# Attention and retention in one block: sixteen retention projections inside the last batch's second walk, its row sums on GpSimd

**Profile.** One profiled execution on the slowest core, in us unless ns is written; L12 is line 12 of the kernel. 1 busy time (PEld: TensorE's weight loads), 2 busy tenths in 40 slices (PEclk: granted clock), 3 DMA queues, 4 the chain that ended last, 5 costly groups with the idle time before them and its releaser, 6 DMA issues. The chain is left out here.

```text
span 1959.7 us, 41215 instructions
## 1 busy us (share of the span) xinstructions
PE 1884.3 (96%) x17348; PEld 1442.9 (74%) x17348; DVE 1134.3 (58%) x2164; ACT 788.2 (40%) x1309; POOL 829.4 (42%) x656
## 2 busy tenths in 40 slices
PE   7999999999999999999999999879869999899998
PEld 6777777777677677677677677758647788799997
DVE  4536556557556556656656657754684353455555
ACT  3224444344344344344344343541234241366654
POOL 2116677667677668677678665030000000100003
PEclk9999999999999999999999999989989999899999
DMA  6132122122121122121222210120022202699994
GB/s 212 55 91 71 34 76 71 39 82 71 39 77 61 50 82 61 50 76 50 61 66 66 74 47 23 51 69 22 2 78 95 97 1 90 265 410 368 360 364 148
DMA packets 107960, 201.02 MB, mean 103 GB/s; under 512 B 9376, under 2 KB 46688, under 8 KB 102672
## 3 DMA queue, kind: packets, MB, share of 16 engines
q1 hardware_dynamic: 106320, 194.18, 29.2%
q0 software_dynamic: 1472, 4.40, 0.7%
HBM read 184.38 MB, written 14.18 MB: 101 GB/s over the span
## 5 line engine op out<-in xcount | busy, mean ns | idle before, releaser
L306 POOL TENSOR_TENSOR arena<-arena,probT 128x512 f32<-128x512 f32 x392 | 502.1, 1281 | 231.5 <-ACT probT L358 207.3
L461 DVE TENSOR_REDUCE negm<-bank 128x1 f32<-128x512 f32 x512 | 326.9, 685 | 182.0 <-PE bank L620 177.6
L442 DVE TENSOR_TENSOR probT<-bank,arena 128x512 f32<-128x512 f32 (+1 forms) x512 | 291.3, 616 | 209.9 <-PE bank L632 209.9
L358 ACT ACTIVATE probT<-probT 128x1024 f32<-128x1024 f32 x256 | 271.1, 1059 | 227.7 <-DVE probT L442 214.9
L352 ACT ACTIVATE arena<-bank 128x512 f32<-128x512 f32 x128 | 76.4, 597 | 474.6 <-PE bank L595 474.5
L282 POOL TENSOR_TENSOR h_lo<-ctx_raw,h_hi 128x512 fp32r<-128x512 f32 x124 | 160.6, 1295 | 173.4 <-ACT h_hi L335 168.6
L650 PEld LDWEIGHTS bank<-probT,arena 128*32 128x32 f32 x4096 | 104.0, 109 | 93.7 <-ACT probT L358 93.1
L595 PE MATMUL bank<-h_hi,w_hi 128*128 128x512 f32 x512 | 152.7, 420 | 11.3 <-ACT h_hi L335 11.3
L632 PEld LDWEIGHTS bank<-q,k 32*128 32x128 f32 x4096 | 126.0, 186 | 46.4 <-issue 44.1
L595 PE MATMUL bank<-w_hi,h_hi 128*128 128x512 f32 x512 | 152.3, 419 | 0.0
L632 PE MATMUL bank<-q,k 32*128 32x128 f32 x4096 | 150.2, 283 | 0.5 <-DVE probT L442 0.5
(11 more groups left out here) (266 smaller groups left out, 2761.7 us busy)
## 6 DMA issues: line engine op xcount, KB each, us to landing
arena<-w SPq DMA_DIRECT2D x10, 4096.0 KB, 14.6
w_sb<-w SPq DMA_DIRECT2D x40, 1024.0 KB, 7.5
x_res<-bias_table SPq DMA_DIRECT2D x64, 512.0 KB, 5.0
ctx_raw<-ctxT SPq DMA_DIRECT2D x124, 256.0 KB, 3.2
slots<-arena SPq DMA_DIRECT2D x17, 256.0 KB, 3.0
arena<-down SPq DMA_DIRECT2D x11, 256.0 KB, 2.7
b_sb<-b SPq DMA_DIRECT2D x10, 256.0 KB, 7.2
arena<-slots SPq DMA_DIRECT2D x10, 256.0 KB, 6.1
```

The source lines that it names most:

```text
L306: pool.tensor_tensor(total[:, g], total[:, g], part, ALU.add).then_inc(add_step, 1)
L358: act.activation(pT[:, u % 2, j:j + 2], pT[:, u % 2, j:j + 2], ACT.Exp).then_inc(exp_done, 1)
L442: dve.tensor_tensor(pT[:, u % 2, j, i0:], sc[:, i0:], shift[:, g, j].unsqueeze(1).broadcast_to([P, ST - i0, T]), ALU.add).then_inc(shifted, 1)
L461: dve.tensor_reduce(negm[:, c, h:h + 1], sc[:], AX.X, ALU.max, negate=True).then_inc(max_done, 1)
```

**Timings so far.**

- median time: 1963.48 us (1962.46 to 1963.66)
- span of the profiled execution: 1959.7 us
- PE busy: 1884.3 us (96%)
- DVE busy: 1134.3 us (58%)
- ACT busy: 788.2 us (40%)
- POOL busy: 829.4 us (42%)
- PE busy in 1220 to 1280 us (second walk of the last batch): 50.3 of 60 us
- PE busy in 1280 to 1300 us, granted clock: 11.8 of 20 us, 0.73
- PE busy in 1300 to 1420 us: 110.4 of 120 us
- PE busy in 1420 to 1460 us: 26.4 of 40 us

**Computes.**

```python
# cross attention, 16 heads of 32
q = shape(layernorm(x) @ wq); k = shape(ctx @ wk); v = shape(ctx @ wv)
weights = softmax(einsum('bhtd,bhsd->bhts', q, k) + bias)
x = x + merge(einsum('bhts,bhsd->bhtd', weights, v)) @ wo
# retention
h = rmsnorm(layernorm(x), ln1_w)
q, k, v = (h @ Wq.T), (h @ Wk.T), (h @ Wv.T); g = sigmoid(h @ Wg.T)
S = sigmoid(gamma) * S + k_t v_t ; y_t = q_t S          # over the 128 rows, as decayed scores
y = group_norm(y) * gn_w + gn_b
z = layernorm(x) + (g * y) @ Wo.T
x = x + ...                                              # then a gated MLP, then a routed MLP of 8 experts
```

**Change tried.** The two phases become one block. The last batch's second walk gets one retention projection job per step on TensorE (16 of the 32 jobs), its row sums move from TensorE's ones matmuls to GpSimd's adds, as in the other batches, and the splitting of four weight matrices, the norms of batches 0 to 6 and the decay table go into the steps before and inside the walk. The projection's results are copied out by ScalarE instead of VectorE. After the walk the decayed scores and mixing of batches 0 to 3 stand between jobs 16 to 19, the group norm is done for four batches at a time, and further jobs stand between its steps. The low parts of the last three weight matrices, the normed rows and the last addition to the residual go to GpSimd. New buffers lie in space that attention has finished with.

```diff
 RING_BANKS = 5
 LAG = C * G
 LAST_T = B * C * G
-LAST_U = LAST_T - C * G
+HALF = B // 2
+LAST = B - 1
 STEPS = LAST_T + LAG + 1
 SHIFT_STEP = LAG - 2
 TOTAL_STEP = 2 * LAG - G + 1
 Q_STEP = STD_STEP + 2
...
+ITEMS = (("Wk", 0), ("Wq", 1), ("Wv", 0), ("Wg", 1), ("Wk", 2), ("Wq", 0), ("Wo", 0))
+JOBS = ([(0, g, 0) for g in range(G)] + [(1, g, 0) for g in range(G)] + [(2, b, 0) for b in range(HALF)]
+        + [(3, g, 0) for g in range(G)] + [(2, b, 1) for b in range(HALF)] + [(4, g, 1) for g in range(G)]
+        + [(5, g, 1) for g in range(G)] + [(3, g, 1) for g in range(G)])
+TAIL_JOBS = 4 * G
+SPLIT_AT = {LAST_T - 1: [(0, c) for c in range(DC)]}
+SPLIT_AT |= {LAST_T + t0 + c // 2: [(i, c), (i, c + 1)] for i, t0 in ((1, 2), (2, 6), (3, 8)) for c in (0, 2)}
 
...
+        kT = [by_group(v_slot(2)), by_group(v_slot(1))]
+        qT = [by_group(slot(k[:, 0])), by_group(v_slot(0))]
+        v_ret = [slot(k[:, i]).rearrange("p (b d) -> p b d", b=HALF) for i in (1, 3)]
+        gT = [by_group(slot(k[:, 2])), by_group(slot(k[:, 0]))]
+        yT = [by_group(arena[:, 14336:16384]), by_group(slot(k[:, 1]))]
...
+        item_raw = [x_res[:, 0:4], x_res[:, 0:4], x_res[:, 0:4], late, z[:, 0:4], z[:, 4:8], z[:, 4:8]]
+        item_w = [(w_hi[:, s], w_lo[:, s]) if s < 2 else (ctx_hi[:, 0], ctx_lo[:, 0]) for _, s in ITEMS]
+
+        def job_bank(n):
+
+            return bank[6] if n < TAIL_JOBS or n % 2 else bank[4]
...
-                    u = t - LAG
-                    if 0 <= u < LAST_U:
-                        add_up(u)
-                pool.wait_ge(moments, MOMENTS_DONE[0] + 2)
-                for b in range(B - 1):
-                    pool.tensor_scalar(normal[:, b, :], x_res[:, b, :], r_mv[:, b, 0:1], r_small[:, 6, b:b + 1],
-                                       ALU.subtract, ALU.mult).then_inc(normed, 1)
+                    if 0 <= t - LAG < LAST_T:
+                        add_up(t - LAG)
+                item_low(4)
+                pool.wait_ge(res_in[0], 32)
+                pool.wait_ge(item_lo, 5 * DC)
+                pool.wait_ge(front, FRONT_SCALES[0])
+                for b in range(HALF):
+                    base(b)
+                item_low(5)
+                for b in range(HALF):
+                    gate_lo(b)
+                item_low(6)
+                pool.wait_ge(item_lo, 7 * DC)
+                pool.wait_ge(front, FRONT_SCALES[2])
+                for b in range(HALF, B):
+                    base(b)
+                for b in range(B):
+                    pool.wait_ge(o_out, b + 1)
+                    pool.tensor_tensor(x_res[:, b, :], x_res[:, b, :], z[:, b, :], ALU.add)
 
             @block.scalar
             def _(act):
...
+                def keep_job(n):
+                    item, g, f = JOBS[n]
+                    act.wait_ge(proj_mm, n + 1)
+                    if n == 0:
+                        act.wait_ge(o_mm, C * G * LAST)
+                    elif n in (4, 8, 12, 16):
+                        act.wait_ge(st_mm, HG * (LAST_T - LAG + n))
+                    elif n == 20:
+                        act.wait_ge(o_mm, LAST_T)
+                    elif n == 28:
+                        act.wait_ge(sc_mm, HALF)
+                    src = job_bank(n)[:]
+                    if item == 2:
+                        act.activation(v_ret[f][:, g, :], src, ACT.Copy).then_inc(proj_out, 1)
+                    else:
+                        dst = (kT, qT, None, gT, kT, qT)[item][f][:, g]
+                        act.activation(dst, src.rearrange("p (b t) -> p b t", b=HALF),
+                                       ACT.Sigmoid if n >= 28 else ACT.Copy).then_inc(proj_out, 1)
+
+                def keep_y(b):
...
                         dve.wait_ge(o_mm, u - 1)
-                        if u - 2 < LAST_U:
-                            dve.wait_ge(add_step, adds_done(u - 2))
+                        dve.wait_ge(add_step, adds_done(u - 2))
...
+                    if 0 <= t - MOMENT_STEP < 2:
+                        moment(2 * (t - MOMENT_STEP))
+                        moment(2 * (t - MOMENT_STEP) + 1)
+                    if t == ROOT_STEP:
+                        scales(0)
+                    if t == ROOT_STEP + 1:
+                        dve.wait_ge(front, FRONT_SCALES[0])
+                        for b in range(HALF):
+                            normal(b)
+                    for i, c in SPLIT_AT.get(t, ()):
...
+                for g in range(G):
+                    invert(LAST * G + g)
+                divide(LAST)
+                dve.wait_ge(decay_step, 4)
+                weigh(0)
+                residual(LAST)
+                dve.wait_ge(x_done, B)
+                dve.bn_stats(stats[:, LAST, :], x_res[:, LAST, :]).then_inc(front, 1)
+                dve.wait_ge(front, FRONT_MOMENTS[2] - 1)
+                dve.bn_aggr(r_mv[:, LAST, :], stats[:, LAST, :]).then_inc(front, 1)
+                weigh(1)
+                scales(2)
+                dve.wait_ge(front, FRONT_SCALES[2])
+                normal(LAST)
+                pair_stats(0)
+                weigh(2)
+                low_h(LAST)
+                pair_stats(1)
+                weigh(3)
+                pair_stats(2)
+                pair_stats(3)
+                spreads(0)
+                factors(0)
+                for b in range(HALF):
+                    gate(b)
+                weigh(4)
+                weigh(5)
+                pair_stats(4)
+                weigh(6)
+                pair_stats(5)
+                weigh(7)
+                pair_stats(6)
+                pair_stats(7)
+                spreads(1)
+                keep(0)
+                factors(1)
+                gate(4)
+                gate(5)
+                gate_lo(4)
+                keep(1)
+                gate(6)
+                gate_lo(5)
+                keep(2)
+                gate(7)
+                gate_lo(6)
+                keep(3)
+                gate_lo(7)
+                for b in range(HALF, B):
+                    keep(b)
...
                                            v[:, m % (C + 1), i, h * DH:(h + 1) * DH], pT[:, u % 2, j, i, :],
                                            start=(c == 0 and g == 0 and i == 0),
                                            stop=(c == C - 1 and g == G - 1 and i == ST - 1))
-                    if u >= LAST_U:
-
-                        if u == LAST_U:
-                            pe.wait_ge(kv_out, 2 * LAST_T)
-                        for i in range(ST):
-                            for j in range(HG):
-                                mm = pe.matmul(kv_bank[j * DH:(j + 1) * DH, g * T:(g + 1) * T], ones[:],
-                                               pT[:, u % 2, j, i, :], start=(c == 0 and g == 0 and i == 0),
-                                               stop=(c == C - 1 and g == G - 1 and i == ST - 1))
                     mm.then_inc(o_mm, 1)
...
+                def job(n):
+
+                    item, g, f = JOBS[n]
+                    if n in (0, 4, 8, 12, 20, 24):
+                        pe.wait_ge(item_lo, DC * (item + 1))
+                    if n == 0:
+                        pe.wait_ge(h_lo_done, HALF)
+                        pe.wait_ge(kv_out, 2 * LAST_T)
+                    elif n < TAIL_JOBS or n == TAIL_JOBS + 1:
+                        pe.wait_ge(proj_out, min(n, TAIL_JOBS))
+                    elif n == TAIL_JOBS:
+                        pe.wait_ge(shifted, HG * LAST_T)
+                    else:
+                        pe.wait_ge(proj_out, n - 1)
+                    if n == TAIL_JOBS:
+                        pe.wait_ge(h_lo_done, LAST)
+                    if n == 19:
+                        pe.wait_ge(h_lo_done, B)
+                    hi, lo = item_w[item]
+                    for i, (hs, ws) in enumerate(((h_hi, hi), (h_hi, lo), (h_lo, hi))):
+                        for c in range(DC):
+                            if item == 2:
+                                lhs, rhs = hs[:, f, c, g, :], ws[:, c, :]
+                            else:
+                                lhs, rhs = ws[:, c, g * P:(g + 1) * P], hs[:, f, c]
+                            mm = pe.matmul(job_bank(n)[:], lhs, rhs, start=(c == 0 and i == 0), stop=(c == DC - 1 and i == 2))
+                    mm.then_inc(proj_mm, 1)
+
...
                     if t < LAST_T:
                         project(t, 0)
+                    elif t - LAST_T < TAIL_JOBS:
+                        job(t - LAST_T)
+                    if t in TURN_AT:
+                        turn_h(TURN_AT[t])
...
-                for b in range(RING_BANKS - 1):
-                    turn_h(b)
-                output(B - 1)
-                for b in range(RING_BANKS - 1, B - 1):
-                    turn_h(b)
-
-
-def retention_phase(nc, env):
-
...
+                job(16)
+                for g in range(G - 1):
+                    sum_up(LAST * G + g)
+                job(17)
+                sum_up(LAST * G + G - 1)
```

(234 more changed lines are left out.)

633 lines of the change are left out of this document (225 added, 408 removed).

**Outcome.** The edit saved 0.69% of the run time.

The changed kernel takes 1949.24 us (median of 4 runs, 1948.82 to 1949.47), the kernel before 1962.97 us on the same chip (1960.83 to 1963.66): a ratio of 0.9931, 95% interval 0.9917 to 0.9945. That is 13.7 us less, where 42 were forecast; the time lies above the range.

A forecast was written before the change was run, and what follows sets the result against it. TensorE was taken to bound nearly the whole kernel; a walk of 90 us from 1220, then 88 us of work and 14 of waits, ends retention near 1412 instead of 1454.7: 42 us less, 1921 us, range 1905 to 1940.

The forecast's parts named there:

- the range: Whole kernel: 1905 to 1940 us around the predicted 1921 us.
- retention end at 1412 us: End of the retention phase: forecast near 1412 us instead of 1454.7, giving 42 us less.
- the forecast's 1220: Start of the last batch's second walk, taken as 1220 us, so that 90 us more ends it near 1310.
- What follows the walk: Retention behind the last second walk: 88 us of TensorE work plus 14 us of waits, 102 us.
- an attention output at 2 us: Behind the walk: one attention output on TensorE, counted as 2 us of the 88 us of work.
- The pace of TensorE in the walk: Last second walk: turned scores 1.2, projection job 3.0 and mix 1.1, about 5.3 us a unit on TensorE.
- they will hinder each other somewhat: 5.6 us a unit, 90 us: Last second walk: TensorE, GpSimd and VectorE, all near 5.2 us, hinder each other slightly; 5.6 us a unit, 90 us.
- three engines that are each busy for about 5.2 us a unit: Last second walk, per unit: TensorE about 5.3 us, GpSimd's four adds 5.1, VectorE's shifts 2.5 to 2.7 plus 2.
- The forecast's 2 us a unit for VectorE's splits and norms: Last second walk: VectorE's splits and norms estimated at 2 us a unit, on top of its shifts.
- 15 units as 16: Second walk before the change: read as 16 units from 1216.7 to 1278.8 us, 62 us, 3.9 us each.
- The rival that was named: Walk: adds delay exponent buffer release; 9.9 us a unit, walk 158 us, kernel 1989 us; chance of slower by over 0.2%: 0.03.
- what follows retention: The kernel after the retention phase: claimed unchanged in time.

**Why the prediction was wrong.**

The direction was right and the size was not: 42 us were forecast and 13.7 came. The forecast had retention end at 1412 us of the span; it ended at 1443.9, 31.9 later. That is a walk longer by 34.7 us and a part behind it longer by 3.3, less 6.2 because the walk began at 1213.8 and not at the forecast's 1220.

**What follows the walk: right in its length, partly by luck.** It was to take 102 us instead of 176, 88 of work and 14 of waits, because 16 of 32 projections and the group norm's gaps leave it. It measured 105.3 us, but with TensorE busy for 95.2 and idle for 10.1: the work was put too low (an attention output at 2 us took 3.7, and some matmuls ran at the lower clock) and the waits too high. The step where the last outputs go side by side with the second half's group norm worked: the longest gap there is 3.4 us, in front of the fourth output, where the kernel before had 5.7 us in front of the first.

**The pace of TensorE in the walk: right where it is free.** The forecast had 5.3 us a unit for turned scores, a projection job and the mix; undisturbed units take 5.1 us.

**The walk's length: wrong, and the failing step is "they will hinder each other somewhat: 5.6 us a unit, 90 us".** The walk took 124.7 us. It was argued from three engines that are each busy for about 5.2 us a unit, with 0.3 us added for hindrance. Two things were left out. Both lengthen VectorE's chain of work, on which TensorE waits for the next shift of scores or for the low part of the next weight matrix (the part that VectorE makes by subtracting the high part):

- *GpSimd's adds slow VectorE.* A 128x512 fp32 subtraction with both inputs in SBUF took 1.40 us on average in the walk, 0.68 in the kernel before, and 0.78 when the adds were cut to one column (0.69 for the last four, beside which GpSimd had nothing else to do). With the adds so cut the walk took 106.0 instead of 124.7 us and the kernel 1932.1 instead of 1949.2. The forecast's 2 us a unit for VectorE's splits and norms was an estimate without a row, and the only such subtractions in the walk before ran while GpSimd was idle. The Trainium skill, page SBUF — State Buffer, section "SBUF: two separate sides", says that a VectorE instruction in a 2-port mode, or one with two SBUF inputs beside a GpSimd instruction that reads SBUF, and the GpSimd instruction exclude each other from a shared port pair: whichever starts first has it for its whole length. The trace agrees for the subtraction, which has two SBUF inputs and is slowed, and for the shift with an input in PSUM, which is not (0.68 in both). The decay rows have one tensor input and are slowed as well (0.28 to 0.47 us); whether they run in a 2-port mode no run here shows.
- *Program order makes VectorE wait for others' side work.* The low part of a weight matrix stood ahead of the next shift, its high part behind exponents and the projection's copy on ScalarE. VectorE stood 22.9 us for this and for the like parts of the normed rows. With the low parts one step later, two weight matrices loaded and their high parts made earlier, and nothing left out, the walk took 111.4 us and the kernel 1935.8.

Both changes together gave a walk of 100.0 us, 24.7 less, and a kernel of 1923.2 us, with the last batch's row sums left out. Alone they gave 18.7 and 13.3: they share part of the same chain. The first of these numbers also holds what little the adds cost by holding buffers (1.2 us of VectorE's waits). **The main cause that 42 us became 13.7 is this lengthening of VectorE's chain between shifts, 24.7 us, by the contention with GpSimd first and by the waits in program order second.**

TensorE paid for the 24.7 us twice, with 17.4 us of standing and 7.4 us of slower matmuls: it stood four times for 3.5 to 5.2 us (the first of these four waits, at the walk's start, neither change removed), and behind each it ran at the lower level of its clock, 1.2 GHz (granted 0.53 in 1304.6 to 1310 us), so that a job took 5.4 us (1252.88 to 1258.30) instead of 2.9 (1260.48 to 1263.42).

The other 10 us of the walk are a plain omission in the sum: the walk also holds an attention output of 3.7 us, the other batches' last scores, and a wait for the very first low parts. The forecast also read 15 units as 16 in the walk before, which began at 1210.6, was 68.1 us long and not 62, and held such an output too. The 90 us didn't rest on this, but the start at 1220 did, and it hid 6.2 of the 10 us: with both causes taken away the walk ended at 1313.8 where 1310 was forecast, and the kernel's 1923.2 us lie that near to 1921 partly by luck.

**The rival that was named, the adds holding the two exponent buffers, did not happen:** VectorE waited 1.2 us for an add, once. The adds cost through VectorE's speed, not through the buffers.

**Why it is still faster:** the walk grew by 56.6 us and the part behind it shrank by 70.7, 14.1 less in all. Hardly any of that is idle time filled. Over both stretches TensorE's idle time fell only from 37.8 to 34.7 us: 18.4 less behind the walk, 15.4 more in it. Its busy time fell from 206.4 to 195.4 us, because the row sums, 17.6 us, are gone from it, while part of the walk's matmuls now ran at the lower clock (granted 0.89, before 1.00). The walk also began 3.2 us later than before, and what follows retention, forecast as unchanged, took 2.2 us less; no run was made to tell why.

**What to carry to other kernels.**

When work moves beside other work, take its duration from a row in which the same neighbours were running: an fp32 VectorE instruction with two SBUF inputs beside a stream of GpSimd adds cost twice its time here. Equal busy sums of three engines are not a pace; read what each in-order engine does between two links of the unit's chain, and put side work there only if its inputs were ready a step ago. Before moving work onto an idle GpSimd, look at which VectorE instructions on the path take no input from PSUM: here those with two SBUF inputs and the scalings in SBUF were slowed, the norm statistics were not.

**What the runs showed of the hardware.**

- The contention is uneven. GpSimd's 448 adds of the changed kernel have a median of 1.28 us, as before, with single ones of up to 3.2 us. From the walk's start on, where the contention is, the mean of 57 adds is 1.376 us, 7% above the 1.281 of the kernel before; the mean of VectorE's 16 subtractions doubled. A subtraction took between 0.68 and 1.80 us, so it waited for up to about 1.1 us, less than one add. GpSimd's adds in the kernel after, with min, median and max in ns:

```profile
L419 POOL TENSOR_TENSOR arena<-arena,probT x448: 1265/1282/3222, 162.9 to 1342.2; 128x512 f32<-128x512 f32 x150
```

The adds from the walk's start to the end of retention (count, busy us and mean ns):

```profile
L419 POOL TENSOR_TENSOR arena<-arena,probT 128x512 f32<-128x512 f32 x57 | 78.5, 1376 | 24.3 <-ACT probT L498 20.0
```

VectorE's subtractions, with min, median and max in ns:

```profile
L772 DVE TENSOR_TENSOR w_lo<-x_res,w_hi x12: 678/1446/1775, 1214.5 to 1279.5; 128x512 fp32r<-128x512 f32 x12
L772 DVE TENSOR_TENSOR w_lo<-arena,w_hi x4: 1257/1758/1799, 1287.6 to 1299.4; 128x512 fp32r<-128x512 f32 x4
```

- A load came late because of its place in the queue: that of the second weight matrix stood behind a bias load that waited for a shift. It was free to go at 1218.5 us, was issued at 1233.45 and took 8.1 us to land; ScalarE waited 2.0 us for it.
- GpSimd takes 2.07 us for a subtract-and-multiply of one 128x512 fp32 input, more than for an add of two (1.28); VectorE takes 0.55 (the last batch's row in the kernel before).
